# Cross attention with its operands on row halves, four query chunks, and turned maxima of two heads in one item

## The edit

The operands stay in SBUF as the projections write them: head 0 of a pair on partitions 0 to 63, head 1 on 64 to 127, in one tensor `QK` with three buffers (q high, q low, k high, k low). The trip through DRAM is gone. A score tile is four 64-row products per head, issued alternately for the two heads; the fourth holds the shift and the mask row. A turned maximum is one item for both heads and takes two banks. There are four query chunks of 512, 384, 384 and 321, so the outputs take one bank, and the items get four; probabilities have six buffers of half the width. The turned shift is put behind the next maximum, items that followed an even key tile follow the odd one, and the products with the values are issued for two key tiles at a time.

```diff
-XC0 = 7
+XCT = (0, 4, 7, 10, 13)
+XNC = 4
...
 def cross_plan():
...
+    for p in range(XP):
+        for c in range(XNC):
+            here = order.index(("shift", p, c))
+            following = next((it for it in order[here:] if it[0] == "max"), None)
+            if following and (p or c):
+                when["shift", p, c] = when[following] + 1e-3
+    head, after, tail, _ = interleave(tiles, [(at, it) for it, at in when.items()])
+    for (key, _), (following, _) in zip(tiles, tiles[1:]):
+        if key[2] % 2 == 0 and following[2] == key[2] + 1:
+            after[following] = after[key] + after[following]
+            after[key] = []
+    banks, at = {}, 0
+    for group in (head, *(after[key] for key, _ in tiles), tail):
+        for _, it in group:
+            banks[it] = at
+            at += 2 if it[0] == "max" else 1
...
-    SRING, RING, SETS = 3, 3, 3
+    SRING, RING, SETS = 3, 4, 6
...
-        o_ps = m.psum[:, 3:5, :].rearrange("p a b -> p (a b)")
-        aux = lambda n: m.psum[:, 5 + n % RING, :]
+        o_ps = m.psum[:, 3, :]
+        aux = lambda n: m.psum[:, 4 + n % RING, :]
...
-                        sp.dma_start(d.xdense[p % 2, part], dense[:, part, 0:SX]).then_inc(dense_out, 16)
...
-                    for tile, half, part in ((m.QHH, 0, 0), (m.KHL, 0, 2), (m.KHL, 1, 3), (m.QHH, 1, 0),
-                                             (m.QL, 0, 1), (m.KM, 0, 2)):
-                        sp.dma_start(tile[XD * half:XD * half + XD, p % 2, :, 0:SX],
-                                     d.xdense[p % 2, part].rearrange("(h d) q -> d h q", h=2)).then_inc(rows_in, 16)
...
+                    for h in range(2):
+                        sp.dma_start(m.QR[XD * h:XD * h + 1, p % 2, q0:q0 + n],
+                                     rows.rearrange("(h t) q -> h (t q)", h=2)[h:h + 1, 0:n]).then_inc(shift_in, 16)
...
-                        last = nc.tensor.matmul(bank[0:rows, 0:keys], m.QHH[:, side, h, P * t:P * t + rows],
-                                                m.KHL[:, side, h, k0:k0 + keys], start=True, stop=True)
+                        for h in range(2):
+                            half = slice(XD * h, XD * h + XD)
+                            last = nc.tensor.matmul(aux(n + h)[0:rows, 0:keys], QK[half, 0, P * t:P * t + rows],
+                                                    QK[half, 2, k0:k0 + keys], start=True, stop=True)
...
-                    nc.tensor.matmul(out, m.KHL[:, par, h, keys], m.QHH[:, par, h, cols], start=True, stop=True)
-                    last = nc.tensor.matmul(out, m.KM[:, par, h, keys], m.QL[:, par, h, cols], start=False, stop=True,
-                                            skip_group_check=True)
+                    if n + 1 >= SRING:
+                        pe.wait_ge(exp_done, n + 1 - SRING + 1)
+                    sides = [(QK[:, 2, keys], QK[:, 0, cols]), (QK[:, 2, keys], QK[:, 1, cols]),
+                             (QK[:, 3, keys], QK[:, 0, cols]), (m.KR[:, keys], m.QR[:, p % 2, cols])]
+                    for i, (k_side, q_side) in enumerate(sides):
+                        for h in range(2):
+                            half = slice(XD * h, XD * h + XD)
+                            last = nc.tensor.matmul(s_ps(n + h)[0:rows, 0:hi - lo], k_side[half], q_side[half],
+                                                    start=(i == 0), stop=True, skip_group_check=(i > 0))
...
+                    at = set_of[p, c, kt]
+                    if kt % 2 == 0 and at:
+                        for i in range(max(0, at - (2 if sets[at - 1][2] % 2 else 1)), at):
+                            weigh(*sets[i])
```

More of the change, by code:

```diff
@@ L849, in _ @@
                 sp.wait_ge(row_ready, 1)
[L850 to L854, removed]
+                sp.wait_ge(rows_set, 4)
+                for h in range(2):
+                    sp.dma_start(m.KR[XD * h + 1:XD * h + 2, 0:SX], mask_row[:, :]).then_inc(rows_in, 16)
+                sp.wait_ge(rows_in, 32)
             @block.gpsimd
@@ L951, in cross_items, with groups_of @@
     out = []
[L952 to L955, removed]
-    return out
-XQS = [(0, P * XC0), (P * XC0, SX - P * XC0)]
-XKTS = [XC0, XKT]
-XNT = [XC0, XKT - XC0]
+    for t in range(XCT[c], XCT[c + 1]):
+        for i, (k0, keys) in enumerate(pieces(min(P * t + P, SX))):
+            out.append(("max", p, c, t, k0, keys, i))
+    return out
+XQS = [(P * XCT[c], min(P * XCT[c + 1], SX) - P * XCT[c]) for c in range(XNC)]
+XKTS = XCT[1:]
+XNT = [XCT[c + 1] - XCT[c] for c in range(XNC)]
+def groups_of(c):
+    return [range(k, min(k + 2, XKTS[c])) for k in range(0, XKTS[c], 2)]
 def cross_plan():
@@ L968, in cross_plan @@
     for p in range(XP):
-        for c in range(2):
+        for c in range(XNC):
             n = XQS[c][1]
@@ L972, in cross_plan @@
                 q0 = max(0, P * kt - XQS[c][0])
-                segments = [(lo, hi) for lo, hi in ((q0, BANK), (max(q0, BANK), n)) if lo < hi]
-                tiles += [((p, c, kt, h, lo, hi), hi - lo + OVERHEAD) for h in range(2) for lo, hi in segments]
+                tiles.append(((p, c, kt, q0, n), 2 * (n - q0 + OVERHEAD)))
     turn = sum(w for _, w in tiles) / XP
-    first = sum(w for k, w in tiles if k[0] == 0 and k[1] == 0) / turn
+    end = [sum(w for k, w in tiles if k[0] == 0 and k[1] <= c) / turn for c in range(XNC)]
     items = []
@@ L982, in spread @@
             items.append((turn * (a + (b - a) * i / len(group)), it))
-    FIRST_LATE = (-0.06, first - 0.07)
-    SECOND = ((0.25, 0.47), (0.48, 0.96))
+    maxima = lambda p, c: cross_items(p, c) + [("shift", p, c)]
     np_ = len(pieces(SX))
     nv = -(-XKT // 4)
-    for p in range(XP):
[L990 to L998, removed]
@@ L999, in cross_plan @@
-    return tiles, interleave(tiles, items)
+    project = lambda p, n: [(k, p, n) for k in "qk"]
+    spread(project(0, 0), -0.30, -0.29)
+    spread(maxima(0, 0), -0.20, -0.10)
+    spread(project(0, 1) + [("v", 0, 0)], -0.09, -0.07)
+    spread(maxima(0, 1), -0.06, -0.02)
+    spread(project(0, 2), 0.00, 0.02)
+    spread([("v", 0, 1)], 0.03, 0.04)
+    spread(maxima(0, 2), 0.05, 0.20)
+    spread(project(0, 3), 0.10, 0.14)
+    spread([("v", 0, 2), ("v", 0, 3)], 0.16, 0.22)
+    spread(maxima(0, 3), 0.23, 0.46)
@@ new lines, in cross_plan @@
+    for n in range(np_):
+        spread(project(1, n), 0.30 + 0.07 * n, 0.37 + 0.07 * n)
+    spread([("v", 1, n) for n in range(nv)], 0.60, 0.90)
+    for c, (a, b) in enumerate(((0.47, 0.55), (0.60, 0.72), (0.72, 0.88), (0.88, 1.06))):
+        spread(maxima(1, c), a, b)
+    for p in range(2, XP):
+        a, b = (0.60, 1.05) if p == 2 else (p - 2 + 0.06, p - 2 + 0.95)
+        spread([it for n in range(np_) for it in project(p, n)], a, b)
+        spread([("v", p, n) for n in range(nv)], p - 0.93, p - 0.15)
+        for c, (a, b) in enumerate(((-0.92, -0.80), (-0.80, -0.60), (-0.60, -0.35), (-0.35, -0.03))):
+            spread(maxima(p, c), p + a, p + b)
@@ new lines, in cross_plan @@
+    for p in range(XP):
+        for c in range(XNC):
+            items.append((turn * (p + end[c] + 0.06), ("sum", p, c)))
+    order = [it for _, it in sorted(items, key=lambda x: x[0])]
+    when = {it: at for at, it in items}
+    for p in range(XP):
+        for c in range(XNC):
+            here = order.index(("shift", p, c))
+            following = next((it for it in order[here:] if it[0] == "max"), None)
+            if following and (p or c):
+                when["shift", p, c] = when[following] + 1e-3
@@ new lines, in cross_plan @@
+    head, after, tail, _ = interleave(tiles, [(at, it) for it, at in when.items()])
[8 more added lines that the diff above has]
+            at += 2 if it[0] == "max" else 1
+    placed = lambda group: [(banks[it], it) for _, it in group]
@@ L1002, in attend_cross @@
+    return tiles, (placed(head), {key: placed(x) for key, x in after.items()}, placed(tail), banks)
 def attend_cross(nc, d, m):
-    tiles, (head, after, tail, number) = cross_plan()
-    items = head + [x for key, _ in tiles for x in after[key]] + tail
-    W = XQS[0][1]
+    pairs, (head, after, tail, number) = cross_plan()
+    items = head + [x for key, _ in pairs for x in after[key]] + tail
+    tiles = [(p, c, kt, h, lo, hi) for (p, c, kt, lo, hi), _ in pairs for h in range(2)]
+    W = BANK
@@ L1007, in attend_cross @@
     key_rows = lambda kt: min(P, SX - P * kt)
     np_ = len(pieces(SX))
-    sets = list(dict.fromkeys(key[:3] for key, _ in tiles))
+    sets = list(dict.fromkeys(key[:3] for key in tiles))
     set_of = {key: i for i, key in enumerate(sets)}
@@ L1012, in attend_cross @@
     tiles_until = {}
-    for n, (key, _) in enumerate(tiles):
+    for n, key in enumerate(tiles):
         tiles_until[set_of[key[:3]]] = n + 1
-    SRING, RING, SETS = 3, 3, 3
+    SRING, RING, SETS = 3, 4, 6
     sums = [n for n, it in items if it[0] == "sum"]
@@ L1028, in attend_cross @@
         junk = sb("xjunk", [P, RING, BANK], F16)
```

(112 more changed lines are left out.)

143 lines of the change are left out of this document (55 added, 88 removed).

## The computation

```python
x = layernorm(x + self_attention(x))                 # 2048 x 256, 16 heads of 16
q = (x @ Wq) * 64 ** -0.5                            # 16 heads of 64
k, v = split(ctx @ Wkv)                              # 1601 keys
dots = where(mask, q @ k.T, neg)
dots = where(triu(ones(2048, 1601), 1601 - 2048 + 1), neg, dots)
x = layernorm(x + softmax(dots) @ v @ Wo + bo)
x = layernorm(x + ffn(x))                            # quantised, with a convolution
```

## The kernel as it stood

| what | value |
|---|---|
| median of 2 runs | 1487.03 us |
| profiled execution: its time / span | 1483.82 us / 1481.7 us |
| TensorE busy (9298 products) | 1200.1 us, 81% |
| VectorE busy | 1020.7 us, 69% |
| ScalarE busy | 717.4 us, 48% |
| GpSimd busy | 525.5 us, 35% |
| granted TensorE clock, mean | 0.913 |
| first exponential of cross attention | 629.41 us from the start |

### Its profile

How to read it: one execution, slowest core, us unless ns; L and a number is a source line. 1 busy time by engine, 2 the same in 40 slices (tenths; PEclk the granted TensorE clock), 3 DMA queues, 4 the chain that set the end, 5 groups by cost and what they waited for, 6 DMA issues and landing times. The chain is left out here.

```text
span 1481.7 us, 24352 instructions
## 1 busy us (share of the span) xinstructions
PE 1200.1 (81%) x9298; PEld 589.3 (40%) x9298; DVE 1020.7 (69%) x2051; ACT 717.4 (48%) x1463; POOL 525.5 (35%) x273
## 2 busy tenths in 40 slices
PE   5768998899899769789899999999998993384534
PEld 3422223333223457344444444444444431272223
DVE  6769988788875276577575757566665612986978
ACT  3135776677787622124444444444444452325762
POOL 8000000000000031045767676766676795510004
PEclk9769999999999976799999999999999996597967
DMA  3700003020000240530404040312213003510001
GB/s 103 174 33 1 1 1 47 2 47 1 2 2 2 69 159 17 157 66 14 122 14 122 14 115 21 98 37 77 48 57 76 14 23 92 203 40 1 1 0 57
DMA packets 36378, 78.86 MB, mean 53 GB/s; under 512 B 6241, under 2 KB 16514, under 8 KB 35878
## 3 DMA queue, kind: packets, MB, share of 16 engines
q1 hardware_dynamic: 36070, 77.03, 19.0%
q0 software_dynamic: 192, 0.27, 0.2%
HBM read 49.09 MB, written 28.18 MB: 52 GB/s over the span
## 5 line engine op out<-in xcount | busy, mean ns | idle before, releaser
L1130 POOL TENSOR_TENSOR total<-total,xprobs 128x1410 f32<-128x1410 f32 (+12 forms) x160 | 397.3, 2483 | 235.9 <-ACT xprobs L1178 231.4
L1178 ACT ACTIVATE xprobs<-psum 128x193 f32<-128x193 f32 (+5 forms) x560 | 222.7, 428 | 337.1 <-PE psum L1332 187.5
L532 DVE TENSOR_REDUCE mx<-psum 128x2 f32<-128x1024 f32 (+3 forms) x320 | 328.0, 1061 | 70.5 <-PE psum L583 39.8
L513 ACT ACTIVATE probs<-psum 128x512 f32<-128x512 f32 (+3 forms) x640 | 295.7, 538 | 149.8 <-PE psum L629 87.0
L1218 DVE CUSTOM_DVE_ANT_0 xjunk<-psum,contraction_rows 128x512 f16<-128x512 f32 (+3 forms) x448 | 239.4, 584 | 85.8 <-PE psum L1282 48.7
L624 PE MATMUL psum<-contraction_rows 64*128 64x512 f16 (+3 forms) x640 | 176.0, 356 | 25.1 <-ACT probs L513 14.0
L1309 PE MATMUL psum<-xprobs,v_st 128*64 128x193 f32 (+5 forms) x1120 | 181.9, 440 | 7.6 <-ACT xprobs L1178 7.3
L575 PE MATMUL psum<-contraction_rows 64*128 64x512 f16 (+3 forms) x640 | 148.0, 367 | 28.9 <-DVE mx L532 26.2
L1327 PE MATMUL psum<-QHH,KHL 128*128 128x193 f16 (+5 forms) x560 | 165.7, 302 | 2.9 <-ACT xprobs L1178 2.4
L1277 PE MATMUL psum<-KHL,QHH 128*128 128x512 f16 (+3 forms) x448 | 147.7, 350 | 25.1 <-DMA KM<-xdense_qk 15.2
L1328 PE MATMUL psum<-contraction_rows,KM 128*128 128x193 f16 (+5 forms) x560 | 164.5, 298 | 0.0
(11 more groups left out here) (184 smaller groups left out, 1710.9 us busy)
## 6 DMA issues: line engine op xcount, KB each, us to landing
xdense_qk<-xdense SPq DMA_DIRECT2D x32, 400.2 KB, 4.1
QHH<-xdense_qk SPq DMA_DIRECT2D x16, 400.2 KB, 7.1
KHL<-xdense_qk SPq DMA_DIRECT2D x16, 400.2 KB, 7.0
contraction_rows<-dense_qk SPq DMA_DIRECT2D x48, 128.0 KB
at<-att_x SPq DMA_DIRECT2D x3, 2048.0 KB, 8.4
att_x<-att SPq DMA_DIRECT2D x8, 448.0 KB, 2.5
contraction_rows<-xdense_qk SPq DMA_DIRECT2D x8, 400.2 KB, 10.3
KM<-xdense_qk SPq DMA_DIRECT2D x8, 400.2 KB, 11.4
```

What stands on the lines that cost most here:

```text
L513: nc.scalar.activation(probs[:, i % SETS, j, q0:], s_ps(n)[:, q0:], ACT.Exp, scale=1.0 / SELF_ONE).then_inc(exp_done, 1)
L532: nc.vector.tensor_reduce(mx[c][:, j:j + 2, t, i], pair(n)[:, :, 0:keys], AX, ALU.max).then_inc(aux_used, 1)
L1130: nc.gpsimd.tensor_tensor(total[0:rows, c, :, q0:n], total[0:rows, c, :, q0:n], probs[0:rows, i % SETS, :, q0:n], ALU.add).then_inc(sum_do ...
L1178: nc.scalar.activation(probs[0:rows, i % SETS, h, lo:hi], s_ps(n)[0:rows, 0:hi - lo], ACT.Exp, scale=1.0 / XONE).then_inc(exp_done, 1)
```

## A guess before measuring

The prediction took TensorE to set the pace in the middle of cross attention; 44 us (maxima, diagonals) + 13 (operand wait) + 15 (start) - 8 (given back) = 64 us less, giving 1423 us, range 1385 to 1472.

## On the chip

Slower: a run takes 0.59% more time than it did.

The kernel after the change takes 1495.79 us (median of 14 runs, 1492.72 to 1498.38) against 1486.41 us before (13 runs): ratio 1.0059, 95% interval 1.0044 to 1.0074. It is slower by 9 us, where 63 us less was forecast. The profiled execution has a span of 1494.4 us.

What follows compares the result with a forecast made beforehand.

Steps and rivals of the forecast that it cites:

- TensorE sets the pace in the middle, not VectorE or GpSimd: Middle of cross attention: TensorE is busy 75.43 of 80 us, VectorE 52.90 and GpSimd 55.03.
- Score work of equal length on row halves: Score products: four 64-row products replace a head's two 128-row ones, two heads side by side; the work doesn't shrink.
- Turned maxima of two heads in one pass, 5 us less per turn and 0.5 us of diagonals: TensorE's turned maxima: cost 10 us per turn, 5 go, plus about 0.5 of diagonals; 44 us over eight turns.
- The wait for operands that are laid out again, 13 us: TensorE's wait for laid-out operands, 13.3 us in six turns, goes with the round trip through DRAM.
- 15 us at the start: Start, TensorE busy 34.08 of 40 us at clock 0.77 while operands travel: an estimated 15 us gained.
- 8 us given back for bursts: TensorE sometimes waits for VectorE: 4.5 banks per burst, two-bank maxima, twice as many shifts; 8 us lost.
- the sum: The forecast's total for the whole kernel: 44 + 13 + 15 - 8 = 64 us.
- The way to the other side: Bursts and paired score banks stall TensorE 1 us in some 136 groups, more at 32 shifts; ends near 1,500 us.
- The score banks' share: Three score banks, taken in pairs, help the bursts stall TensorE by 1 us per group; no separate size given.

## Looking back

### Why the prediction was wrong

The main cause of the outcome is that the items (turned maxima, projections, shifts and sums) of two key tiles are issued in one burst. TensorE works in order, a burst needs on average 4.75 of the four item banks (76 banks in 16 bursts per turn), and when it needs more, TensorE stops, with all later score tiles behind it, until VectorE has worked off the first items. In a steady turn (the work of one pair of heads in the middle of cross attention, 77.3 us before and 81.7 after) TensorE waits 8.5 us for VectorE instead of 2.2. With nothing but the bursts undone the kernel took 1459.87 us instead of 1495.79, and with bursts alone put into the kernel before it took 1587.16 us instead of 1484.46. The bursts are 36 us of the 73 us between the forecast and the time after; the rest is told below.

- **TensorE sets the pace in the middle, not VectorE or GpSimd: right before the change.** Afterwards no engine sets it: in a turn of 81.7 us TensorE is busy 71.3, VectorE 51.9 and GpSimd 55.0, and each waits for another.
- **Score work of equal length on row halves: right.** Six score products of 384 columns take 0.49 us, that is 0.16 us per pair of heads, and the score products together, counted as in the next point, 20.5 us per turn before and 20.8 after. With VectorE's maxima cut short and every TensorE product kept, the kernel took 1443.12 us, so the row halves were not what made it slower.
- **Turned maxima of two heads in one pass, 5 us less per turn and 0.5 us of diagonals: nearly right.** Counting from the start of each product to the start of the next, less the waits, the maxima took 10.9 us per turn before and 6.4 after, and the diagonal products of maxima and scores 4.2 and 4.0: 4.7 us less, where 5.5 was forecast.
- **The wait for operands that are laid out again, 13 us: right in kind.** It was 1.65 us per turn in the four turns compared (6.6 / 4), and it is gone.
- **15 us at the start: half.** The first exponential starts 32.6 us earlier (596.76 instead of 629.41 us), but the first pair ends only 7.6 us earlier. Its turn also carries the maxima of two pairs, and the bursts cost there as well: with them undone it ended another 16.0 us earlier.
- **8 us given back for bursts: the step that failed.** The burst was seen, and its size of 4.5 banks on four was nearly right (it is 4.75), but together with the added shifts it was priced at 1 us per turn. After the change TensorE waits 6.3 us per turn more for VectorE, and with the bursts undone 4.1 us of them went, with 1.8 us of TensorE's busy time, while 2.4 us of waits for ScalarE came; in the whole kernel that gave back 36 us, where 8 were allowed. The error was to compare VectorE's work with the time of a turn, where it has room, instead of asking what the fifth bank of a burst waits for. It waits for the whole chain of the first items: in the stop of 3.00 us that was ScalarE's reciprocal, three VectorE steps of a sum, and the first head of a maximum.
- **A second cost that the sum didn't have: the clock.** The granted clock over four turns was 0.99 before and 0.96 after, and 1.00 with the bursts undone. Behind a stop of 3.00 us it stood at 0.50, the lower level of 1.2 GHz, from 1021 to 1027 us. With the same 2860 products TensorE was busy 71.3 us per turn in bursts and 69.6 without. The Trainium skill, TensorE: Matmul & The Clock Gate, section "A second HAM failure mode: psum-queue depth-cycling", says that short idle times between groups of products, as they cycle through PSUM banks, can make the clock swing and cost throughput; the swing from 1.00 to 0.50 and back agrees.
- **A third: changes of shape on TensorE.** The sum took the products of each kind by themselves. Where a product of 128 rows and 512 columns of a projection is followed by another 128-row product, that one starts 0.22 us later; where a 64-row product follows, as after the change, 0.31 us later (0.216 and 0.312 us at full clock). Products of unlike shape (128 or 64 rows, and the values' 64 columns of weights) follow each other 44 times per turn before and 68 times after. If each of the 24 more costs the 0.096 us between the two, that is 2.3 us per turn, an estimate from these figures, and half of what the maxima gave; no run took it away. The projections, whose number is the same, took 12.4 us per turn before and 13.7 without bursts, both at a clock of about 1.00.
- **The way to the other side was named:** stalls of 1 us per burst group, by the bursts and by the three score banks taken in pairs, ending near 1,500 us. The measured 1495.79 us is close to that time, in part by luck: a burst stalled TensorE for half as long (8.5 us in 16 bursts, 0.5 us each), and the clock, the changes of shape and the smaller gain at the start made up the rest. The time lies within 2% of the one before, an outcome that was given a chance of 0.19. The score banks' share did not show while items came in bursts: with four score banks and three item banks the kernel took 1543.51 us.

The Trainium skill, TensorEngine Tiling (Array Packing), section "PSUM Bottleneck", says that packing speeds up TensorE but not the emptying of PSUM, which may become the limit after a fourfold speed-up. This trace, with two heads in a pass, agrees in part: TensorE's maxima fell from 10.9 to 6.4 us per turn, and VectorE's work was 50.6 and 51.9 us; but VectorE was not full, it was the order of issue that made TensorE wait.

Taken together, per steady turn: maxima and diagonals -4.7, operand wait -1.7, waits for VectorE +6.3, waits for ScalarE +1.3 (2.0 instead of 0.7), and the other products +3.3 (lower clock, changes of shape, four shifts instead of two) come to +4.5 us; the turn grew by 4.3.

What the bursts don't explain: without them a steady turn is 78.4 us, still no shorter than the 77.3 us before, where the forecast made it 6 us shorter. TensorE is busy 3.1 us less per turn and no longer waits 1.7 us for operands, but it waits 4.4 us for ScalarE instead of 0.7, which the sum put at nothing, and 4.4 us for VectorE instead of 2.2, about half of it at the transposes of shifts, for a bank that a sum or a projection held. Cutting VectorE's maxima to 64 columns as well took this turn only to 77.1 us. Whether a fourth score bank or another order of sums and shifts would then bring out the shorter maxima was not tried, so the cause of this part stays open.

### What to carry to other kernels

An engine that issues in order and fills buffers for several others should get small pieces in turn, not bursts: count the buffers of the largest burst against those there are, and price the first one too many by the whole chain that empties the first buffer, not by the consumer's average load. A consumer that is busy 64% of the time can still stop its producer. Where a stop lowers the clock, as here, it is paid for twice. And count how often the shape of the products changes, not only how many there are.

### What else the runs showed of the hardware

Issuing in pairs has a use too: with VectorE's maxima cut short in both, a steady turn is 75.3 us in bursts and 77.1 us without, and waits for ScalarE are 2.0 instead of 4.2 us per turn. So these bursts cost time only where VectorE couldn't take them. Stops of up to 2.7 us were left in that kernel with bursts, and its granted clock was 1.00 over the four turns.

A change of shape between TensorE's products shows in these groups of six. Before, a 128-row score product follows; after the change, 64-row products:

```profile
808.16 1.46 PE L114 MATMUL psum<-x,contraction_rows 128*128 128x512 f16 x6
809.47 0.33 PE L1327 MATMUL psum<-QHH,KHL 128*128 128x384 f16 x1
```

```profile
826.95 1.47 PE L112 MATMUL psum<-contraction_rows 128*128 128x512 f16 x6
828.35 0.66 PE L1353 MATMUL psum<-QK 64*128 64x384 f16 x6
```

The next group starts after 1.31 us before and after 1.40 us now. In the four turns the last of the six is followed after 0.215 to 0.217 us in all 16 places before where the next product has 128 rows and 128 columns of weights, and after 0.311 to 0.313 us in all 16 places after the change where 64-row products come next. Why it takes longer there is not shown.

Small VectorE operations seem to be held up by GpSimd. Turning maxima into shifts (L1234) works on 8 or 6 columns and takes between 172 and 1845 ns in the trace after. One of the long ones, in VectorE's timeline after:

```profile
990.32 1.82 DVE L1234 TENSOR_SCALAR xshift<-xmred 128x6 f16<-128x6 f32 x1
```

and GpSimd's:

```profile
988.40 3.71 POOL L1137 TENSOR_TENSOR total<-total,xprobs 128x768 f32<-128x768 f32 x2 [2.31 <-ACT xprobs L1182]
```

VectorE's operation ends at 992.14 us, GpSimd's second addition at 992.11 (start plus duration). All 16 such operations in the four turns end 0.03 us behind the end of a GpSimd operation that was under way. The Trainium skill, SBUF — State Buffer, section "SBUF: two separate sides", says that a VectorE operation in a two-port mode, or one with two inputs from SBUF against a GpSimd operation that reads SBUF, needs a pair of SBUF ports that GpSimd uses too, and that whoever starts first holds it for a whole instruction while the other is blocked. The ends agree with that, but the rows don't show in which mode these operations ran, and no run here took GpSimd's additions away to show it. The change doubled these shifts, from 8 to 16 in four turns; at means of 1072 and 1044 ns that is 2 us more of VectorE per turn.
